# A mixture of experts on one core: rows dispatched by lists of row numbers, in four lanes that add into sums in DRAM

## The diff under test

The row table and the result table are gone. The hidden rows are stored once, in `h_rows`. Each expert has a list of its own in DRAM, with room for 1,024 entries of 8 bytes: a row number and a weight. The eight indirect DMAs of each batch now scatter these entries. The tiles, in order of expert, are dealt in four consecutive stretches to four lanes, one to each buffer. A lane loads its weights only where the expert differs from that of the lane's last tile. GpSimd gathers the 128 rows of a tile by an indirect DMA over the loaded list, and adds the weighted results to the lane's own sum in DRAM, of 1,024 rows and 128 spare ones, by an indirect DMA with `compute_op=ALU.add`. In the end the four sums are read back plainly and added. The ranking on VectorE has fewer operations for each batch, and the tile table is computed once, after the last batch. Below is the core of the diff.

```diff
+LANES = NBUF
+TOKENS = B * C
+BLOCKS_E = TOKENS // P
+EMPTY_BLOCK = E * BLOCKS_E
+ACC_ROWS = TOKENS + P
+Z = ACC_ROWS // P
...
-    tok_rows = nc.dram_tensor("tok_rows", [(TILES + NBUF) * P, T], f32).ap()
-    ffn_rows = nc.dram_tensor("ffn_rows", [TILES * P, T], f32).ap()
+    h_rows = nc.dram_tensor("h_rows", [ACC_ROWS, T], f32).ap()
+    list_d = nc.dram_tensor("list_d", [(EMPTY_BLOCK + 1) * P, 2], u32).ap()
+    lanes_d = [nc.dram_tensor(f"lane{n}_d", [ACC_ROWS, T], f32).ap() for n in range(LANES)]
...
+            def store_hidden(b):
+                sp.wait_ge(S["h_ready"], b + 1)
+                sp.nop(nofuse=True)
+                sp.dma_start(h_rows[b * C:(b + 1) * C, :], h[:, :]).then_inc(S["h_stored"], 16)
...
+            rounds_used = sp.value_load(used[0:1, 0:1], min_val=LEAST_TILES // LANES, max_val=ROUNDS)
+
+            def load_expert(r, n, first):
+                i = n * rounds_used + r
+                e = sp.value_load(etab[0:1, 0, bass.ds(i, 1)], min_val=0, max_val=E - 1)
+                if first:
                     sp.dma_start(W[:, n, :], wexp[bass.ds(e, 1), :, :].rearrange("a p n -> (a p) n")).then_inc(w_in[n], 16)
-                    load_rows(i, n)
-                    sp.wait_ge(S["y_copied"], (r - 1) * NBUF + n + 1)
-                    sp.nop(nofuse=True)
-                    sp.dma_start(ffn_rows[bass.ds((i - NBUF) * P, P), :], YR[:, n, :]).then_inc(y_out[n], 16)
+                else:
+
+                    last = sp.value_load(etab[0:1, 0, bass.ds(i - 1, 1)], min_val=0, max_val=E - 1)
+                    sp.dma_start(W[:, n, :], wexp[bass.ds(e, 1), :, :].rearrange("a p n -> (a p) n"),
+                                 cond=(e != last)).then_inc(w_in[n], 16)
+
+            def load_list(r, n):
+                i = n * rounds_used + r
+                block = sp.value_load(etab[0:1, 1, bass.ds(i, 1)], min_val=0, max_val=EMPTY_BLOCK)
+                sp.dma_start(ent[:, n, :], list_d[bass.ds(block * P, P), :]).then_inc(ent_in[n], 16)
 
             for n in range(NBUF):
-                load_weights(n, n)
+                load_expert(0, n, True)
             sp.wait_ge(S["scattered"], 16 * TOP * B)
-            sp.wait_ge(S["results_filled"], 16 * (TILES // FILL))
+            sp.nop(nofuse=True)
             for n in range(NBUF):
-                load_rows(n, n)
+                load_list(0, n)
 
             with sp.Fori(1, ROUNDS + 1) as r:
-                with sp.If((r - 1) * NBUF < tiles_used):
-                    load_tiles(r)
+                with sp.If((r - 1) < rounds_used):
+                    for n in range(NBUF):
+                        sp.wait_ge(xr_in[n], 16 * r)
+                        sp.nop(nofuse=True)
+                        sp.wait_ge(S["cur_ready"], (r - 1) * NBUF + n + 1)
+                        sp.nop(nofuse=True)
+                        load_list(r, n)
+                        sp.wait_ge(S["y_ready"], (r - 1) * NBUF + n + 1)
+                        sp.nop(nofuse=True)
+                        load_expert(r, n, False)
...
+            for n in range(NBUF):
+                sp.wait_ge(y_out[n], 16 * rounds_used)
+            sp.nop(nofuse=True)
+            for b in range(B):
+                for n in range(LANES):
+                    sp.dma_start(YG[:, b, n, :], lanes_d[n][b * C:(b + 1) * C, :]).then_inc(yg_in[b], 16)
...
-            fill_rows(0, E + NBUF)
+            blocks = list_d[0:EMPTY_BLOCK * P, :].rearrange("(p a q) w -> p a (q w)", p=P, a=EMPTY_BLOCK // P)
+            row = pattern[:, :, :].rearrange("p q w -> p (q w)")
+            pool.dma_start(blocks, row.unsqueeze(1).broadcast_to([P, EMPTY_BLOCK // P, 2 * P])).then_inc(S["lists_filled"], 16)
+            pool.dma_start(list_d[EMPTY_BLOCK * P:(EMPTY_BLOCK + 1) * P, :].rearrange("(a q) w -> a (q w)", a=1),
+                           row[0:1, :]).then_inc(S["lists_filled"], 16)
+            pool.dma_start(h_rows[TOKENS:ACC_ROWS, :], zeros[:, 0:T]).then_inc(S["lists_filled"], 16)
+            for n in range(LANES):
+                pool.dma_start(lanes_d[n].rearrange("(p a) t -> p (a t)", p=P), zeros[:, :]).then_inc(S["lanes_filled"], 16)
...
-                pool.wait_ge(S["filled"], b * FILL_SIGNAL + FILL_FIRST)
-                nc.gpsimd.tensor_tensor(poolpad[:, 0:1], powc[:, 0:1], powc[:, 0:1], ALU.add).then_inc(S["idx_copied"], 1)
+                pool.wait_ge(S["lists_filled"], 48)
+                pool.wait_ge(S["weights_ready"], b + 1)
+                nc.gpsimd.tensor_copy(idx[:, :], slotp[:, :]).then_inc(S["idx_copied"], 1)
                 pool.wait_ge(S["idx_copied"], 2)
-                nc.gpsimd.tensor_copy(idx[:, :], slotp[:, :]).then_inc(S["idx_copied"], 1)
-                pool.wait_ge(S["idx_copied"], 3)
                 for k in range(TOP):
-                    pool.indirect_dma_start(tok_rows, bass.IndirectOffsetOnAxis(idx[:, k:k + 1], 0), h[:, :],
+                    pool.indirect_dma_start(list_d, bass.IndirectOffsetOnAxis(idx[:, k:k + 1], 0), ents[:, b, k, :],
                                             None).then_inc(S["scattered"], 16)
                 pool.sem_clear(S["idx_copied"])
 
             for b in range(B):
...
-                fill_rows(b * FILL_ROWS + E + NBUF, FILL_ROWS)
                 tail(b)
-                fill_results(b)
-
-
-
-            pool.wait_ge(S["stored_ready"], 1)
-            for b in range(B):
-                need = pool.value_load(stored[0:1, b:b + 1], min_val=16 * (C * TOP // P // NBUF), max_val=16 * ROUNDS)
-                for n in range(NBUF):
-                    pool.wait_ge(y_out[n], need)
-                    nc.gpsimd.tensor_tensor(poolpad[:, b * NBUF + n:b * NBUF + n + 1], powc[:, 0:1], powc[:, 0:1], ALU.add).then_inc(S["pool_paused"], 1)
-                pool.wait_ge(S["pool_paused"], NBUF * (b + 1))
-                for k in range(TOP):
-                    pool.indirect_dma_start(YG[:, b, k, :], None, ffn_rows,
-                                            bass.IndirectOffsetOnAxis(idxall[:, b, k:k + 1], 0)).then_inc(yg_in[b], 16)
+
+            pool.wait_ge(S["h_stored"], 16 * B)
+            pool.wait_ge(S["lanes_filled"], 16 * LANES)
+
+            def gather(n, turn):
+                pool.wait_ge(ent_in[n], turn)
+                pool.nop(nofuse=True)
+                pool.indirect_dma_start(XR[:, n, :], None, h_rows, bass.IndirectOffsetOnAxis(ent[:, n, 0:1], 0)).then_inc(xr_in[n], 16)
+
+            def add_rows(n):
+                pool.nop(nofuse=True)
+                pool.indirect_dma_start(lanes_d[n], bass.IndirectOffsetOnAxis(cur[:, n, 0:1], 0), YR[:, n, :],
+                                        None, compute_op=ALU.add).then_inc(y_out[n], 16)
+
+            def keep_entries(n):
+
+                nc.gpsimd.tensor_copy(cur[:, n, :], ent[:, n, :]).then_inc(S["cur_ready"], 1)
+
+            pool.wait_ge(S["etab_ready"], 1)
+            rounds_used = pool.value_load(used[0:1, 0:1], min_val=LEAST_TILES // LANES, max_val=ROUNDS)
+            for n in range(NBUF):
+                gather(n, 16)
+            for n in range(NBUF):
+                keep_entries(n)
+            for n in range(NBUF):
+                pool.wait_ge(S["y_copied"], n + 1)
+                add_rows(n)
+                gather(n, 32)
+                if n >= NBUF // 2:
+                    pool.wait_ge(y_out[n - NBUF // 2], 16)
+                    keep_entries(n - NBUF // 2)
+            with pool.Fori(1, ROUNDS) as r:
+                with pool.If(r < rounds_used):
+                    for n in range(NBUF):
+                        pool.wait_ge(S["y_copied"], r * NBUF + n + 1)
+                        add_rows(n)
+                        gather(n, 16 * (r + 2))
+                        after = (n + NBUF // 2) % NBUF
+                        pool.wait_ge(y_out[after], 16 * (r + (n >= NBUF // 2)))
+                        pool.nop(nofuse=True)
+                        keep_entries(after)
...
-                step(v.tensor_tensor(new[:, :], cnt[:, :], lim[:, :], ALU.is_gt))
-                step(v.tensor_tensor_scan(cums[:, :], new[:, :], zer64[:, :], ntile[:, 0:1], ALU.add, ALU.add))
-                step(v.tensor_scalar(nbase[:, :], cums[:, :], -1.0, float(P), ALU.add, ALU.mult))
-                step(v.tensor_tensor(nbase[:, :], nbase[:, :], lim[:, :], ALU.subtract))
-                step(v.tensor_tensor(dif[:, :], nbase[:, :], base[:, :], ALU.subtract))
-                step(v.tensor_tensor(over[:, :], rank[:, :], lim[:, :], ALU.is_ge))
-                step(v.tensor_tensor(over[:, :], over[:, :], dif[:, :], ALU.mult))
-                step(v.tensor_tensor(slot[:, :], rank[:, :], base[:, :], ALU.add))
-                step(v.tensor_tensor(slot[:, :], slot[:, :], over[:, :], ALU.add))
-                step(v.tensor_tensor(slot[:, :], slot[:, :], M[:, :], ALU.mult))
-                step(v.max(slots8[:, :], slot[:, :]))
```

(140 more changed lines are left out.)

29 lines of the change are left out of this document (8 added, 21 removed).

## The program it belongs to

```python
x = x + tanh(g_xattn) * xattn(layernorm(x), ctx, mask, mask, ...)     # 16 heads, width 8
x = x + tanh(g_ffn)   * ffn(layernorm(x), ...)

def ffn(hidden, gate_w, e_bias, gate_proj, up_proj, down_proj, shared...):   # T = 1024 tokens, H = 256, I = 176
    scores = sigmoid(xf @ gate_w.T)                        # 64 experts
    choice = scores + e_bias                               # 8 groups of 8, the best 4 groups by their two best
    topk_idx = top_k(choice inside those groups, 8)
    w = scores[topk_idx]; w = w / (w.sum() + 1e-20) * 2.5
    cw = zeros(T, 64).at[rows, topk_idx].add(w)
    for each expert:
        y += (silu(xf @ Wg.T) * (xf @ Wu.T)) @ Wd.T * cw[:, expert]
    return y + silu(hidden @ shared_gate.T) * (hidden @ shared_up.T) @ shared_down.T
```

## Where the time went without the edit

| what | before |
|---|---|
| measured, median of 3 | 797.07 us |
| the profiled execution | 797.89 us, span 796.0 us |
| TensorE busy | 516.2 us, 65% |
| VectorE busy | 412.1 us, 52% |
| ScalarE busy | 159.3 us, 20% |
| GpSimd busy | 178.5 us, 22% |
| moved by DMA | 151.28 MB, mean 190 GB/s |
| of the span's last chain | PE 35%, DVE 19%, DMA 18%, issue 14% |
| window 520 to 740 us (expert tiles) | PE busy 195.50 us, DMA share 0.95, 308 GB/s, granted clock 1.00 |
| window 762 to 796 us (the last additions) | DVE busy 28.91 us, DMA share 0.15 |

### Profiler output for the unedited kernel

How to read it: one execution, slowest core, us unless ns; L and a number is a source line. 1 busy time by engine, 2 the same in 40 slices (tenths; PEclk the granted TensorE clock), 3 DMA queues, 4 the chain that set the end, 5 groups by cost and what they waited for, 6 DMA issues and landing times.

```text
span 796.0 us, 9721 instructions
## 1 busy us (share of the span) xinstructions
PE 516.2 (65%) x2410; PEld 303.6 (38%) x2410; DVE 412.1 (52%) x1240; ACT 159.3 (20%) x364; POOL 178.5 (22%) x264
## 2 busy tenths in 40 slices
PE   0225193859574848476528959889888988888600
PEld 0111042425241414142213536556555655655300
DVE  7516152685868686858364513333333333333398
ACT  0000032323231323232311212222222222222100
POOL 0022000023141414050541500000034326042240
PEclk9999985655565666555557989999999999999955
DMA  3069613145455555450514549989999999999820
GB/s 95 28 146 389 189 37 61 36 89 216 80 215 91 202 104 205 85 211 2 212 53 158 185 171 284 281 278 278 291 324 324 304 307 336 321 302 307 302 79 26
DMA packets 70236, 151.28 MB, mean 190 GB/s; under 512 B 9777, under 2 KB 44594, under 8 KB 68922
## 3 DMA queue, kind: packets, MB, share of 16 engines
q1 hardware_dynamic: 53554, 99.06, 43.0%
q0 software_dynamic: 15504, 50.87, 16.8%
q10 hardware_dynamic: 1152, 1.05, 0.4%
HBM read 92.52 MB, written 58.23 MB: 189 GB/s over the span
## 4 chain that ended last, share of the span: by engine, by line
PE 35%; DVE 19%; DMA 18%; issue 14%; POOL 5%; SPq 4%; ACT 4%; DVEq 0%; POOLq 0%
PE ps L1060 11%; DMA XR<-tok_rows 11%; PE pt L1075 6%; DVE acc L859 4%; DVE mx L604 3%; PE pav L930 3%; POOL tok_rows L402 3%; ACT XT L478 3%; PE pt L916 3%; DMA YG<-mt 3%; PE pj L1053 2%; PE ps L896 2%; DMA parts_d<-parts 2%; PE pj L877 2%; DMA ffn_rows<-zeros 1%
## 5 line engine op out<-in xcount | busy, mean ns | idle before, releaser
L1060 PE MATMUL ps<-W,XT 128*128 128x352 f32 x356 | 129.8, 487 | 20.3 <-ACT XT L478 19.9
L604 DVE TENSOR_REDUCE mx<-ps 128x2 f32<-128x512 f32 x128 | 85.5, 687 | 84.8 <-PE ps L896 81.9
L453 ACT ACTIVATE PT<-pt 128x512 f32<-128x512 f32 x128 | 74.8, 597 | 244.7 <-PE pt L916 243.8
L916 PE MATMUL pt<-YG 79*128 79x256 bf16 x256 | 69.5, 374 | 65.3 <-DMA YG<-mt 63.0
L824 DVE TENSOR_TENSOR INT<-SIL,ps 128x176 f32<-128x176 f32 x89 | 30.1, 338 | 155.9 <-ACT SIL L483 155.9
L896 PE MATMUL ps<-YG 76*128 76x256 bf16 x256 | 69.4, 370 | 35.3 <-DVE mx L604 35.2
L1075 PE MATMUL pt<-W,INTT 88*128 88x256 f32 x352 | 90.5, 378 | 0.0
L1060 PEld LDWEIGHTS ps<-W,XT 128*128 128x128 f32 x356 | 60.8, 190 | 60.7 <-ACT XT L478 38.9
L1075 PEld LDWEIGHTS pt<-W,INTT 88*128 88x128 f32 x352 | 66.7, 189 | 23.5
L402 POOL DMA_INDIRECT tok_rows<-h,idx x64 | 62.8, 981 | 19.4 <-issue 16.8
L421 POOL DMA_INDIRECT YG<-ffn_rows,idxall x64 | 61.6, 962 | 19.3 <-issue 17.1
(11 more groups left out here) (162 smaller groups left out, 577.8 us busy)
## 6 DMA issues: line engine op xcount, KB each, us to landing
W<-wexp_dram SPq DMA_DIRECT2D x92, 608.0 KB, 5.2
tok_rows<-zeros POOLq DMA_DIRECT2D x33, 512.0 KB, 7.5
ffn_rows<-zeros POOLq DMA_DIRECT2D x32, 512.0 KB, 4.8
XR<-tok_rows SPq DMA_DIRECT2D x92, 128.0 KB, 5.0
ffn_rows<-YR SPq DMA_DIRECT2D x88, 128.0 KB, 4.8
YG<-parts_d SPq DMA_DIRECT2D x72, 64.0 KB
YG<-parts_d SPq DMA_DIRECT2D x24, 192.0 KB
parts_d<-parts SPq DMA_DIRECT2D x8, 384.0 KB, 2.6
```

The costliest lines, as they stand in the source:

```text
L453: nc.scalar.activation(PT[:, hp % QUAD, s, :, :], pt[:, n % 2, :].rearrange("p (h t) -> p h t", h=2), ACT.Exp).then_inc(S["probs_ready"], 1)
L604: v.tensor_reduce(mx[:, tt, 2 * u:2 * u + 2], ps[:, n % 2, :].rearrange("p (h s) -> p h s", h=2), AX.X, ALU.max).then_inc(S["s_used"], 1)
L916: last = mm(pt[:, n % 2, a * T:(a + 1) * T], Kst[:, b % AHEAD, head, s * P:(s + 1) * P], Qst[:, b % AHEAD, head, :], start=True, stop=True)
L1060: last = mm(ps[:, n % 2, 0:2 * I], XT[:, n % 2, k, :], W[:, n % NBUF, k * 2 * I:(k + 1) * 2 * I], start=(k == 0), stop=(k == KF - 1))
```

## Measured

The edit cost 1.3% of the run time.

The changed kernel takes 808.67 us (median of four runs, 804.34 to 811.92) against 797.91 us for the kernel before on the same chip (also the median of four): a ratio of 1.0126, with a 95% interval of 1.0091 to 1.016. It is slower by about 1.3%. The profiled execution took 804.34 us, with a span of 802.5 us. It is the fastest of the four, so its trace explains 6.5 us of the 10.8 us between the two medians.

The account below looks back on a forecast made before the run. The prediction took DMA, busy at 0.95, to bind beside TensorE in the expert stage. Savings at the start, tiles, end and attention summed as 797 - 5 - 3 - 14 - 5 = 770 us, range 742 to 808 us.

Parts of the forecast that it names:

- 3.25 us a tile: Expert stage, 88 tiles: the step was to fall from a mean of 3.28 us to 3.25 us, 3 us saved.
- the late rows: Expert stage: every few tiles the rows, queued behind 608 KB of weights, arrive late; one load took 6.60 us.
- Perfect feeding: Expert stage: with nothing late, TensorE steps at 3.01 us a tile, which would save 88 x 0.27 = 24 us.
- GpSimd's price: Expert stage: an add and a gather cost GpSimd 2.5 us, with entry copy and waits about 3 us a tile.
- The slower path: Expert stage: slow adds in DRAM hold GpSimd and the gathers; 3.7 us a tile, 810 us; slower overall had chance 0.15.
- The freed transfers: Expert stage: lanes skip perhaps 40 of the 92 weight loads of 608 KB, which frees the transfers.
- The start: Before tile one: the 10.92 us wait for zero fills goes, a list load and a gather come; 5 us saved.
- the attention: Attention: 33 MB of zero fills and about 17 small VectorE operations a batch go, mostly hidden; 5 us saved.
- The end: After the tiles: last adds, 4 MB read back at 300 GB/s and a short drain take about 26 us, 14 us saved.

## Looking back

### Why the prediction was wrong

The forecast was 770 us, and 808.67 us came. It left out the work of the engine that issues the loads, SyncE. These are the steps of the forecast, the cause first.

**The cause.** The tile stage takes 325.1 us in place of 283.2 us, 3.69 us a tile in place of 3.22, because SyncE cannot issue a tile's loads faster. For each tile it reads the tile table three times where it read it once, tests a condition, and passes three waits in place of two; that it issues two transfers in place of three does not make up for it. In the 240 us from 500 us on, it waited 5.3 us in all, where it had waited 45.6 us for TensorE in the kernel before. Decisive is the dose: with one more table read on SyncE for each tile, a read that took 0.43 us and served nothing, the time per tile grew by 0.44 us, 39 us in all, and the kernel took 848.2 us in its one execution.

**The step that failed: 3.25 us a tile.** The forecast weighed TensorE's pace of 3.01 us, the late rows and GpSimd's two indirect DMAs, and it left SyncE's stream out altogether, a term put at nothing without a reason. The kernel before had a warning: SyncE waited there only 0.6 us a tile (45.6 us over some 76 tiles), and a table read takes 0.42 us of its stream, so two more of them ask for 0.84 us. Three microseconds saved were forecast for this stage and 41.9 us were lost, a miss of 45 us, of which the start gave 12 us back. The forecast's base was off as well, with less effect: it counted 3.28 us a tile up to 755 us, past the last tile's start, where the trace of the kernel before holds 89 steps in 283.2 us, one every 3.18 us. Perfect feeding of TensorE at 3.01 us was thus worth 15 us and not 24 us.

**GpSimd's price** was too low as well. A gather takes it 1.0 us as assumed, but an indirect DMA that adds takes 1.605 us and not 0.98 us, so its shortest step is 3.28 us, where about 3 us were put down. It is the limit right behind SyncE. With the weight loads moved to ScalarE alone the ratio to the kernel before was 0.9953; with the results written without adding alone, 0.9998; with both edits, 0.9647 (0.9596 to 0.9697), where the changed kernel has 1.0126. Relief of one queue mostly uncovered the other. The two runs without adding leave the sums out and serve only to find the limit; they do not part GpSimd's shorter instruction from the lighter transfers. The Trainium skill, in "DMA: Bandwidth & Descriptors", section "SWDGE vs HWDGE vs iDMA", lists an accumulate during a DMA as open to GpSimd only; the 88 adds of this kernel do stand on POOL, and no run here tried another engine. The slower path that the forecast named, 3.7 us a tile and 810 us, met the number by luck: it had the adds in DRAM as the brake, and the kernel without any adding was only 1.3% quicker. The adds became a brake only behind the first limit: with the weight loads on ScalarE, leaving them out brought another 3.1%.

**The freed transfers** were seen rightly, with 40 of 92 weight loads guessed as skipped and 54 skipped. They are worth much: with every load put back the kernel took 865.91 us, although SyncE had one read less. The row gathers then landed after 5.0 us in place of 2.8 us, and they are in the loop.

**The start** was put at 5 us and the attention at 5 us; together they gave 22.1 us, and nearly all of it came from the attention. A small operation on GpSimd, `rs`, which the normalised rows of each batch wait for, gives the marks. From the last one to the first tile's transposition pass 45.2 us after and 46.1 us before, so the start itself gained 0.9 us. The wait of 10.92 us for zero fills went, but the landing of the last list scatter (7.97 us), a list load and a gather came in its place, as the changed kernel's chain shows (start us, length us, what):

```profile
429.96 7.97 DMA list_d<-ents,idx
438.73 1.68 DMA ent<-list_d
441.20 2.88 DMA XR<-h_rows,ent
```

In the attention 6.0 us were gained up to the first mark and only 1.8 us over the four batches behind it (162.6 us against 164.4 us), although VectorE worked some 27 us a batch there and not 31 us. The last three batches gained 13.4 us (96.2 us against 109.6 us). There GpSimd's queue holds the attention, and the issue of six zero fills, 3.25 us a batch or 9.8 us in all, has gone from it. Put back into the changed kernel, the zero fills moved the first tile to 481 us, where it stood at 444 to 452 us in the profiles of the changed kernel and of its five variants without them, and the kernel took 850.28 us. That is later than in the old scheme (466 us), so the exact share of the fills' traffic there is not shown. The share of VectorE's shorter ranking was not measured by itself.

**The end** was put at 14 us and gave 13.3 us, measured from the last tile's transposition. The number held by luck, for the path was another. The forecast thought it bound by 4 MB at 300 GB/s. In fact SyncE first passes the loop's ten unused rounds, about 0.66 us each, and then issues 32 reads 0.47 us apart, 15 us, and VectorE adds at 2.24 us a batch. The chain of the changed kernel at its end (start us, length us, what), one pass of an unused round and the start of the next, two of the reads and one batch of additions:

```profile
772.97 0.22 issue
773.32 0.17 issue
773.62 0.22 issue
...
778.45 0.34 SPq L381
778.85 0.42 SPq L381
...
785.49 3.71 DMA shared_sb<-lane_d
789.23 0.70 DVE acc L898
789.95 0.43 DVE acc L899
790.41 0.43 DVE acc L900
790.87 0.49 DVE res L903
```

### What to carry to other kernels

Price the queue that issues the loads like any engine: count its table reads, waits and DMA issues for each turn of the loop, at the times that its own rows show, before halving the bytes that it moves. When two engines stand within some tenths of a microsecond of each other, take load off both, since either relief alone shows only the next limit. A load that is issued only behind the last use of its buffer keeps its latency in the loop. Bytes saved elsewhere, as by skipped weights, then pay by shortening that latency, even where the DMA engines are not full.

### What was not expected of the hardware

- One read of a table value into a register on SyncE took 0.27 us, with 0.15 us of arithmetic behind it; one such read for each of 88 tiles cost 39 us of the tile stage where SyncE set the step.
- An indirect DMA over 128 rows of 1 KB holds GpSimd for 1.605 us when it adds and for 1.0 us when it writes plainly or gathers. With the add taken out, it took 0.997 us. Its landing was 2.5 us in place of 3.9 us when the weight loads were moved to ScalarE as well. The Trainium skill, in "Perfetto Trace Analysis", section "DMA Instruction — SWDGE (GPSIMD)", reads the profiled length of such an instruction as the time to generate its descriptors, not to move the data; the landings here, 2.4 to 2.8 times as long as the instruction that issued them (3.9 us for 1.6 us, 2.8 us for 1.0 us), agree.
- A conditional weight load that is skipped occupies SyncE for 0.08 us in place of 0.33 us, but the extra read that decides it costs 0.42 us (0.27 and 0.15 us) each tile.
- With every weight load taken, the busy share of the DMA engines in the tile stage (520 to 730 us) rose from 0.63 to 0.81, and the gathers' landing with it from 2.8 us to 5.0 us.
